# One more group of attention tiles transposed on VectorE and through DRAM, with its surroundings re-timed

## The chip, the cores and the metric

One Trainium2 chip, one core of it. The metric is the device time of one execution in microseconds; the kernel before ran three times, and its median is what the kernel after is set against.

## The reference

Two graph layers over 16 graphs of 1024 nodes and 256 features, in float32. Layer 0 is masked attention of 8 heads, layer 1 is edge attention whose score depends on the kind of edge.

```python
h = relu(layernorm(x))                                  # [16, 1024, 256]
Q, K, V = (einsum('bnf,of->bno', h, W) + bias ...)      # 8 heads of 32
scores = where(adj == 0, -inf, Q @ K.T * 32**-0.5)      # [16, 8, 1024, 1024]
x = x + (nan_to_num(softmax(scores)) @ V) @ Wo.T + bo
h = relu(layernorm(x))
e_k = leaky_relu((h * a_k) @ h.T)                       # k = 0..3
scores = where(adj == k + 1, e_k, -9e15)                # [16, 1024, 1024]
x = x + softmax(scores) @ h
```

## The kernel before, in words

**Tiles, groups, steps.** One graph is one stage of 64 steps (`TILES`). A step is one tile of attention: one head, 128 query nodes, all 1024 keys. Four tiles in a row (four heads, the same nodes) are a group; there are 16 groups, and group g holds tiles 4g to 4g+3. Four groups are a quad. Stage 0 and stage 15 are written out, stages 1 to 14 are a loop. In stage b the edge attention of graph b-1 and the front (norm, projections) of graph b+1 run in the gaps of the attention of graph b.

**One tile.** TensorE (PE) makes the scores of tile s+3 in step s (L1201). VectorE (DVE) masks tile s+2 and takes its least value (L866, which is the heaviest line); each step starts with it, and "step s" below is the stretch from the start of that instruction for tile s+2 to the start of the next one. ScalarE (ACT) takes the exponential of tile s+1 (L591). Then tile s is transposed, and the product with the values follows per group (`values`, L1232, called "av"), which ScalarE copies out (`out_copy`, L616).

**Two ways to transpose.** A plain tile goes through PE (8 transposes, L1213), and its two halves are copied from PSUM by ScalarE (L602) and VectorE (L890). Of the groups in `SWAPPED` (3 to 9 here), the first two tiles go another way: VectorE turns them in blocks of 32 by 32 (`turn`, L878), SyncE (SP) writes them to DRAM in four DMAs of 256 KB (`swap_blocks`, L335) and reads them back in one of 1 MB (L342) in the order that the product wants. The other two tiles of such a group still go through PE, but ScalarE copies both halves (L602, L606), and VectorE copies none.

**SyncE is one queue in program order.** `swap_blocks(b, g)` waits until both tiles of g are turned, issues the four writes, waits until they have landed, waits for av g-1, and issues the read. Every later load or store of the stage stands behind these waits.

**The background.** `background` lists at which step PE makes which other product: `rows` (the transposed row factors of a quad), `h`, `edge` (two per edge tile), `sum`, `front`, `qk`, `value`. `ahead[s]` are made before the transposes of tile s, `behind[s]` after. All of them share two PSUM banks in turn, and PE starts a product only when the product two places earlier in the list has been consumed (`released`). For a `rows` product the consumer is `norm` (L911), a multiplication on VectorE, which also waits until ScalarE has copied out the fourth av of its quad.

**Fronts.** `front_load` reads a part of the next graph's x into the buffer of the row factors once rows 1 has been made; `front_load_x1` reads the rest. VectorE takes their statistics (`front_stats`, L777), aggregates them (L783, L786), GpSimd (POOL) takes the power -0.5 (L524), and VectorE makes the shift from it (`front_shift`, L833). GpSimd's queue is in program order too, and the mask of the last edge tile (`edge_bias`, L518) stands behind that power.

Of the kernel before, what the change touches and what calls it, by code (L numbers as in the profile page):

```python
# [22 lines left out]
QUADS = GROUPS // 4  # L23
# [8 lines left out]
FLAG = 13  # L32
EDGE = 13
AFTER_SUM = tuple(EDGE + 7 + 4 * t for t in range(8))
SWAPPED = tuple(range(3, 10))
BATCH = 4 * 16
TURNED = tuple(HG * g + h for g in SWAPPED for h in range(2))
PLAIN = tuple(t for t in range(TILES) if t not in TURNED)
# [16 lines left out]

def rows_slot(quad):

    return 16 * quad + (19 if 4 * quad + 3 in SWAPPED else 16)


def result_slot(t):
# [65 lines left out]
def two_graph_layers(nc, x, adj, wq, bq, wk, bk, wv, bv, wo, bo, a_cols, y):  # L127
    ctx = ExitStack()
    with ctx:
# [124 lines left out]
        def _(sp):  # L254
# [27 lines left out]
            def edge_adj(o, t, base):  # L282

                if t:
                    sp.wait_ge(g_sel, 2 * SEL * (NT * o + t))
                    settle(sp)
                load_adj(o, t, base + t)
# [62 lines left out]
            def store(o, t):  # L350
                sp.wait_ge(y_made, NT * o + t + 1)
                settle(sp)
                sp.dma_start(y_t[o, t], x1[:, t, :]).then_inc(y_out, 16)
# [11 lines left out]
            def stage(b, later):  # L365
                o, base = b - 1, LOADS * b
                sp.wait_ge(s_mm, TILES * b)
                settle(sp)
                second_stacks(b, 0)
                load_adj(b, NT - 1, base - 1, NT * b + NT - 1)  # L370
                second_stacks(b, 1)
                sp.wait_ge(most_made, NT * (b + 1))
                settle(sp)
                edge_adj(o, 0, base)
                edge_adj(o, 1, base)
                swap_blocks(b, 3)
                edge_adj(o, 2, base)
                swap_blocks(b, 4)
                edge_adj(o, 3, base)
                swap_blocks(b, 5)  # L380
                store(o, 0)
                edge_adj(o, 4, base)
                swap_blocks(b, 6)
                store(o, 1)
                edge_adj(o, 5, base)
                if later:
                    load_xf(b + 1, 3)
                swap_blocks(b, 7)
                store(o, 2)
                edge_adj(o, 6, base)  # L390
                store(o, 3)
                swap_blocks(b, 8)
                if later:
                    front_load(b)
                    sp.wait_ge(y_out, 16 * (NT * o + 4))
                    settle(sp)
                    front_load_x1(b)
                edge_adj(o, 7, base)
                swap_blocks(b, 9)
                store(o, 4)  # L400
                if later:
                    mask_adj(b + 1, 0, base)
                    restore(b)
                store(o, 5)
                if later:
                    mask_adj(b + 1, 1, base)
                store(o, 6)
                if later:
                    mask_adj(b + 1, 2, base)
                store(o, 7)  # L410
                sp.wait_ge(y_out, 16 * NT * (o + 1))
                settle(sp)
                if later:
                    sp.wait_ge(f_tr, 4 * b + 8)
                    settle(sp)
                load_x1(b)
                if later:
                    mask_adj(b + 1, 3, base)
                    first_stacks(b + 1, 0)
                    mask_adj(b + 1, 4, base)  # L420
                    first_stacks(b + 1, 1)
                    mask_adj(b + 1, 5, base)
                    mask_adj(b + 1, 6, base)
# [20 lines left out]
            for t in range(2, NT):  # L444
                sp.wait_ge(most_made, t)
                settle(sp)
                load_adj(0, t, t)
                if t == 2:
                    second_stacks(0, 1)
                if t > 3:  # L450
                    swap_blocks(0, t - 1)
            load_xf(1, 3)
            swap_blocks(0, 7)
            swap_blocks(0, 8)
            front_load(0)
            front_load_x1(0)
            for t in range(NT - 1):
                if t == 1:
# [301 lines left out]
        def _(dve):  # L760
# [255 lines left out]
            def stage(b, earlier, later):  # L1016
                o, base = b - 1, LOADS * b
                ahead, behind = background(earlier, later)
                order = in_order((ahead, behind))
                general = None  # L1020
                made = base - NT if earlier else 0

                def bank(kind, n):
                    return order.index((kind, n), 2) % 2

                def evacuate(kind, n):
                    i = bank(kind, n)
                    if kind == "value":
                        value_add(b, n, i, not earlier)
                    if kind == "out":  # L1030
                        out_add(o, n, i)
                        layer_stats(o, n)
                    if kind == "qk":
                        qk_low(b + 1, n, i)
                    if kind == "h":
                        h_low(o, n, i)
                    if kind == "edge":
                        select(o, n, i, base + n // 2, general)
                        edge_mask(o, n, i, base + n // 2)
                    if kind == "front":  # L1040
                        front_low(b + 1, n, i)

                for s in range(TILES):
                    for t in range(NT - 1):
                        if earlier and s == result_slot(t):
                            result(o, t, pG[bank("sum", t)])
                    if s + 2 < TILES:
                        mask(b, s + 2, not earlier, made)
                    elif later:
                        mask(b + 1, s + 2 - TILES, False, base + NT)  # L1050
                    if earlier and s == result_slot(NT - 1):
                        result(o, NT - 1, pG[bank("sum", NT - 1)])
                    if earlier and EDGE + 2 <= s < EDGE + 2 + 4 * NT and (s - EDGE) % 4 == 2:
                        edge_leaky(o, (s - EDGE - 2) // 4)
                    if earlier and EDGE + 4 <= s < EDGE + 4 + 4 * NT and (s - EDGE) % 4 == 0:
                        t = (s - EDGE - 4) // 4
                        edge_copy(o, t)
                    if earlier and s == 2:
                        norm(o, QUADS - 1, bank("rows", QUADS - 1))
                    for quad in range(QUADS - 1):  # L1060
                        if s == rows_slot(quad) + 1:
                            norm(b, quad, bank("rows", quad))
                    for kind, n in ahead[s - 1] + behind[s - 1] if s and s - 1 not in PROMPT else ():
                        if kind != "edge":
                            evacuate(kind, n)
                    if earlier and s == 4:
                        layer_aggregate(o)
                    for kind, n in ahead[s]:
                        if kind == "edge":
                            evacuate(kind, n)  # L1070
                    if s in TURNED:
                        turn(b, s, not earlier)
                    elif s // HG not in SWAPPED:
                        copy(b, s, not earlier)
                    for kind, n in behind[s]:
                        if kind == "edge":
                            evacuate(kind, n)
                    for kind, n in ahead[s] + behind[s] if s in PROMPT else ():
                        evacuate(kind, n)
                    if s % 16 == 15:  # L1080
                        row_factors(b, s // 16, 4 * b + 8 if later and s > 44 else 4 * b + 4)
                    if earlier and s == 4:
                        layer_shift(o)
                    if earlier and s == 8:
                        general = read_flag(o)
                    if s == 30:
                        flag_rows(b)
                    if later and s in (34, 38, 39):
                        for n in {34: (3,), 38: (2,), 39: (0, 1)}[s]:
                            front_stats(b + 1, n)  # L1090
                    if later and s == 40:
                        front_aggregate(b + 1)
                        front_shift(b + 1)
                    if s == HG * FLAG + HG + 1:
                        flag_cell(b, bank("av", FLAG))
# [371 lines left out]
```

## Time and profile before

| | |
|---|---|
| median of 3 runs | 3795.91 us (3792.12 to 3805.32) |
| the profiled execution's own time | 3792.12 us |
| its span, first to last instruction | 3789.2 us |
| PE busy | 3296.1 us, 87% |
| VectorE busy | 2820.0 us, 74% |
| ScalarE busy | 2452.4 us, 65% |
| GpSimd busy | 1113.5 us, 29% |
| mean granted clock of PE | 0.968 |

The span holds 16 stages, so a stage is some 225 us and a step some 3.5 us. No engine is busy all the time, so the table alone does not say what a step waits for. What moved the time has to be read step by step.

### The profile page before, as it was taken

The page shows a single profiled execution, that of the slowest core. Times are in us where ns is not written, and L with a number is a line of the kernel's source. Part 1 is how long each engine was busy: PE and PEld are TensorE (multiplying, and loading weights), DVE is VectorE, ACT ScalarE, POOL GpSimd, SP SyncE. Part 2 cuts the span into 40 slices and gives each one's busy share as a digit, 9 for nine tenths or more (in the row PEclk, how much of TensorE's full clock was granted, in tenths as well). Part 3 has the DMA queues.
Part 4 walks back from the last instruction along what each step waited for, and adds up shares of the span by engine and source line. Part 5 has one row for each costly group of instructions (what it writes and reads, how often), then busy time and mean ns, then how long its engine had stood idle before and what let it go on. Part 6 is the DMA issues. An engine that isn't in the chain of part 4 may idle for free. (4 is left out here: it accounts for less than half of the span.)

```text
span 3789.2 us, 95892 instructions
## 1 busy us (share of the span) xinstructions
PE 3296.1 (87%) x32304; PEld 2721.5 (72%) x32304; DVE 2820.0 (74%) x5398; ACT 2452.4 (65%) x4548; POOL 1113.5 (29%) x568
## 2 busy tenths in 40 slices
PE   5688989989898998989988898898989989898975
PEld 4476767777777776767777777786777777776764
DVE  4667777777878777777787878777777877877752
ACT  4566666767667576666766667576766757666541
POOL 1132332323233242322323233242322324233212
PEclk8899999999999999999999999999999999999988
DMA  5644646455454654546455454655546465464501
GB/s 131 193 126 129 169 114 186 126 162 161 127 162 123 199 140 134 168 111 190 126 161 158 120 169 121 202 142 150 159 118 173 125 193 155 120 174 113 166 28 42
DMA packets 307768, 546.23 MB, mean 144 GB/s; under 512 B 35520, under 2 KB 200640, under 8 KB 290752
## 3 DMA queue, kind: packets, MB, share of 16 engines
q1 hardware_dynamic: 307136, 538.32, 51.5%
q8 instruction: 333, 5.46, 0.6%
q14 instruction: 299, 2.45, 0.2%
HBM read 286.53 MB, written 134.22 MB: 111 GB/s over the span
## 5 line engine op out<-in xcount | busy, mean ns | idle before, releaser
L866 DVE CUSTOM_DVE_ANT_0 sm<-ps,bias 128x1024 f32<-128x1024 f32 x1024 | 1246.2, 1217 | 77.5 <-issue 27.5
L591 ACT ACTIVATE sm<-sm,mn 128x1024 f32<-128x1024 f32 x1024 | 1179.8, 1153 | 92.2 <-DVE mn L866 90.2
L1213 PE MATMUL pT<-ident,sm 128*128 128x128 f32 x6400 | 868.1, 279 | 141.5 <-ACT pt L602 104.7
L1213 PEld LDWEIGHTS pT<-ident,sm 128*128 128x128 f32 x6400 | 735.0, 142 | 321.8 <-ACT pt L602 151.7
L602 ACT COPY pt<-pT 128x512 f32<-128x512 f32 x800 | 465.7, 582 | 731.5 <-PE pT L1213 596.1
L518 POOL TENSOR_SCALAR gbias<-adj_half 128x512 bf16<-128x512 int32 x256 | 493.1, 1926 | 1294.6 <-DVE mn L989 664.3
L1201 PE MATMUL ps<-ks,qs 96*128 96x512 f32 x2048 | 749.6, 447 | 93.8 <-DVE mn L866 90.1
L501 POOL TENSOR_SCALAR bias<-adj_half 128x512 bf16<-128x512 int32 x256 | 492.9, 1925 | 779.3 <-DMA adj_half<-in_adj_dram 718.6
L1232 PE MATMUL pG<-pt,v 128*32 128x128 f32 x16384 | 535.2, 286 | 108.9 <-DMA pt<-bounce 82.5
L1232 PEld LDWEIGHTS pG<-pt,v 128*32 128x32 f32 x16384 | 460.8, 115 | 193.5 <-DMA pt<-bounce 99.1
L890 DVE COPY pt<-pT 128x512 f32<-128x512 f32 x576 | 395.4, 686 | 248.5 <-PE pT L1213 189.3
L1201 PEld LDWEIGHTS ps<-ks,qs 96*128 96x128 f32 x2048 | 346.2, 192 | 192.7 <-DVE mn L866 151.0
L989 DVE CUSTOM_DVE_ANT_0 sm<-pG,gbias 128x512 f32<-128x512 f32 x256 | 176.6, 690 | 316.9 <-PE pG L1146 272.0
L1288 PE MATMUL pG<-h,pt 128*128 128x256 f32 x1680 | 409.3, 379 | 0.0
L1146 PE MATMUL pG<-hh,parts 128*128 128x512 f32 x1024 | 383.1, 416 | 9.5 <-DVE x L1013 6.8
L1288 PEld LDWEIGHTS pG<-h,pt 128*128 128x128 f32 x1680 | 308.8, 189 | 43.6
L878 DVE STREAM_TRANSPOSE turned<-sm 128x1024 f32<-128x1024 f32 x224 | 278.0, 1241 | 8.4 <-DMA bounce<-turned 4.9
L651 ACT ACTIVATE sm<-sm,mnl 128x1024 f32<-128x1024 f32 x128 | 147.2, 1150 | 155.1 <-DVE mnl L1000 154.9
L1146 PEld LDWEIGHTS pG<-hh,parts 128*128 128x128 f32 x1024 | 199.9, 195 | 61.3 <-DVE x L1013 16.9
L1279 PE MATMUL pT<-ident,sm 128*128 128x128 f32 x1024 | 144.0, 287 | 81.8 <-ACT sm L651 64.8
L1146 PE MATMUL pG<-hh,wqk 128*128 128x512 f32 x512 | 193.1, 419 | 14.7 <-DVE hl L791 8.0
L1146 PE MATMUL pG<-hl,parts 128*128 128x512 f32 x512 | 205.4, 401 | 0.0
(102 smaller groups left out, 3616.8 us busy)
## 6 DMA issues: line engine op xcount, KB each, us to landing
adj_half<-in_adj_dram SPq DMA_DIRECT2D x512, 256.0 KB, 3.6
bounce<-turned SPq DMA_DIRECT2D x448, 256.0 KB, 4.2
pt<-bounce SPq DMA_DIRECT2D x112, 1024.0 KB, 5.1
ks<-parts SPq DMA_DIRECT2D x384, 128.0 KB, 2.6
qs<-parts SPq DMA_DIRECT2D x384, 128.0 KB, 2.9
x<-in_x_dram SPq DMA_DIRECT2D x16, 1024.0 KB, 5.7
out_dram<-x SPq DMA_DIRECT2D x128, 128.0 KB, 4.8
wqk<-ks SPq DMA_DIRECT2D x60, 256.0 KB, 4.8
```

The lines of the kernel that those rows point to most:

```text
L501: nc.gpsimd.tensor_scalar(bias[:, node, c * HALF:(c + 1) * HALF], adj_half[:, c, :], 0.0, BIG, ALU.is_equal, ALU.mult).then_inc(adj_used[c ...
L518: nc.gpsimd.tensor_scalar(half, adj_half[:, c, :], 0.5, BIG, ALU.is_lt, ALU.mult).then_inc(adj_used[c], 1)
L591: nc.scalar.activation(sm[:, ring(t), :], sm[:, ring(t), :], ACT.Exp, scale=-1.0, bias=mn[:, t:t + 1], accum_out=den[:, t:t + 1]).then_inc ...
L602: nc.scalar.copy(pt[:, place(t), 0:NT // 2, :], pT[0][:, :].rearrange("p (m n) -> p m n", n=P)).then_inc(pt_made[0], 1)
L866: nc.vector.tensor_tensor_reduce(out=sm[:, ring(t), :], in0=ps[t % 2][:, :], in1=bias[:, node, :], scale=1.0, scalar=3e38, op0=ALU.add, op ...
L878: nc.vector.transpose(turned[:, t % HG, :, :, :].rearrange("p c m j -> p m c j"), sm[:, ring(t), :].rearrange("p (m c j) -> p m c j", m=NT ...
L890: nc.vector.tensor_copy(pt[:, place(t), NT // 2:, :], pT[1][:, :].rearrange("p (m n) -> p m n", n=P)).then_inc(pt_made[1], 1)
L1146: last = nc.tensor.matmul(out, a, c, start=start and i == 0, stop=stop and i == len(terms) - 1)
L1201: last = nc.tensor.matmul(ps[t % 2][:, c * HALF:(c + 1) * HALF], qs[0:ROWS, head, node * P:(node + 1) * P], ks[0:ROWS, head, c * HALF:(c + ...
L1213: last = nc.tensor.transpose(pT[c][:, j * P:(j + 1) * P], sm[:, ring(t), m * P:(m + 1) * P], ident[:, :])
L1232: last = nc.tensor.matmul(pG[i][HD * h:HD * (h + 1), 0:P], v[:, m, o:o + HD], moving, start=(m == 0), stop=(m == NT - 1))
L1288: last = nc.tensor.matmul(out[:, 0:D], edge_home(t, m // 4)[:, m % 4, :], h1[:, m, :], start=(m == 0), stop=(m == NT - 1))
```

## The change

Group 2 joins the groups whose first two tiles take the way over VectorE and DRAM. With that, `av 2` moves from behind step 12 to ahead of step 14, `rows 0` and `rows 1` from steps 19 and 35 to 17 and 33, and their `norm` from the start of step 20 and 36 to the end of step 18 and 34. `front_load` is issued ahead of `swap_blocks(b, 8)`. The four statistics of the front, before at steps 34, 38, 39 and 39, stand at 34, 35, 38 and 39, and the aggregation moves from step 40 to 39, while the shift stays at 40.

```diff
-SWAPPED = tuple(range(3, 10))
+SWAPPED = tuple(range(2, 10))
...
-    return 16 * quad + (19 if 4 * quad + 3 in SWAPPED else 16)
+    return 16 * quad + (17 if 4 * quad + 3 in SWAPPED else 16)
...
                 edge_adj(o, 1, base)
+                swap_blocks(b, 2)
                 swap_blocks(b, 3)
...
+                if later:
+                    front_load(b)
                 swap_blocks(b, 8)
                 if later:
-                    front_load(b)
                     sp.wait_ge(y_out, 16 * (NT * o + 4))
...
-                if t > 3:
+                if t > 2:
                     swap_blocks(0, t - 1)
             load_xf(1, 3)
             swap_blocks(0, 7)
+            front_load(0)
             swap_blocks(0, 8)
-            front_load(0)
...
-                        if s == rows_slot(quad) + 1:
+                        if s == rows_slot(quad) + 1 and 4 * quad + 3 not in SWAPPED:
                             norm(b, quad, bank("rows", quad))
...
                         copy(b, s, not earlier)
+                    for quad in range(QUADS - 1):
+                        if s == rows_slot(quad) + 1 and 4 * quad + 3 in SWAPPED:
+                            norm(b, quad, bank("rows", quad))
...
-                    if later and s in (34, 38, 39):
-                        for n in {34: (3,), 38: (2,), 39: (0, 1)}[s]:
-                            front_stats(b + 1, n)
+                    if later and s in (34, 35, 38, 39):
+                        front_stats(b + 1, {34: 3, 35: 2, 38: 0, 39: 1}[s])
+                    if later and s == 39:
+                        front_aggregate(b + 1)
                     if later and s == 40:
-                        front_aggregate(b + 1)
                         front_shift(b + 1)
```

## Rows read from the trace of the kernel before

**Rows 1.** The page, costliest groups: VectorE's half of the plain copies.

```profile
L890 DVE COPY pt<-pT 128x512 f32<-128x512 f32 x576 | 395.4, 686 | 248.5 <-PE pT L1213 189.3
```

**Rows 2.** Waits of the whole run: total us, times, longest.

```profile
PE pG L1232 <- DMA pt<-bounce: 82.5, 57, 3.3
...
DVE sm L866 <- POOL bias L501: 15.0, 3, 6.3
```

**Rows 3.** Busy time by stretch: header, then the sum over the 14 loop stages.

```profile
core 0: us, PE busy (x) PEld busy (x) DVE busy (x) ACT busy (x) POOL busy (x), PEclk, DMA share, GB/s
...
sum 3168.30, PE 2837.91 PEld 2350.65 DVE 2460.31 ACT 2142.16 POOL 973.82; mean PE 202.71 PEld 167.90 DVE 175.74 ACT 153.01 POOL 69.56
```

**Rows 4.** Stretches: steps 8 to 13, and step 14, of stage 8.

```profile
1888.40:1908.95 20.55, 16.44 (x204) 12.82 (x205) 17.64 (x30) 16.37 (x32) 1.16 (x1) 1.00 0.08 28
...
1908.95:1911.04 2.09, 1.88 (x10) 1.24 (x9) 1.93 (x4) 1.20 (x2) 0.76 (x1) 1.00 0.40 83
```

**Rows 5.** Engines in order of time: stage 8, steps 8 and 9.

```profile
1891.88 1.23 DVE L866 CUSTOM_DVE_ANT_0 sm<-ps,bias 128x1024 f32<-128x1024 f32 x1 [0.80 <-issue]
...
1893.35 0.69 ACT L647 ACTIVATE parts<-pG,nacol 128x512 fp32r<-128x512 f32 x1
```

**Rows 6.** Engines in order of time: stage 8, the way of group 3 over DRAM.

```profile
1908.85 3.54 SPq L335 DMA_DIRECT2D bounce<-turned  x4
...
1915.90 1.25 DVE L878 STREAM_TRANSPOSE turned<-sm 128x1024 f32<-128x1024 f32 x1 [0.31 <-DMA bounce<-turned]
...
1915.97 0.34 SPq L342 DMA_DIRECT2D pt<-bounce  x1
...
1921.87 1.95 PE L1232 MATMUL pG<-pt,v 128*32 128x128 f32 x64 [2.52 <-DMA pt<-bounce]
```

**Rows 7.** The page, DMA issues: count, KB each, median us from issue to landing.

```profile
pt<-bounce SPq DMA_DIRECT2D x112, 1024.0 KB, 5.1
```

**Rows 8.** Engines in order of time: stage 8, steps 18 and 20, after av 3.

```profile
1924.60 0.47 PE L1146 MATMUL pG<-hh,parts 128*128 128x512 f32 x1
...
1925.48 0.28 ACT L616 COPY ot<-pG 128x128 f32<-128x128 f32 x1
...
1926.46 0.69 DVE L989 CUSTOM_DVE_ANT_0 sm<-pG,gbias 128x512 f32<-128x512 f32 x1 [4.11 <-PE pG L1146]
...
1930.64 0.69 DVE L911 TENSOR_TENSOR ot<-pG,ot 128x512 f32<-128x512 f32 x1
```

**Rows 9.** Stretches: step 18 of stages 1 and 8, and summed over 14.

```profile
330.04:338.30 8.26, 8.02 (x83) 7.00 (x84) 1.84 (x3) 2.48 (x5) 1.92 (x1) 0.62 0.68 172
...
1921.12:1927.08 5.96, 5.21 (x83) 4.65 (x84) 1.85 (x5) 2.38 (x5) 1.92 (x1) 1.00 0.86 208
...
sum 94.27, PE 87.78 PEld 77.35 DVE 25.89 ACT 33.93 POOL 26.92; mean PE 6.27 PEld 5.53 DVE 1.85 ACT 2.42 POOL 1.92
```

**Rows 10.** Step 34 of 14 stages summed, and VectorE's statistics in it.

```profile
sum 57.95, PE 57.95 PEld 49.40 DVE 35.15 ACT 33.34 POOL 27.63; mean PE 4.14 PEld 3.53 DVE 2.51 ACT 2.38 POOL 1.97
...
1984.60 0.75 DVE L777 BATCH_NORM_STATS2 st<-sq 128x6 f32<-128x256 f32 x2
```

**Rows 11.** Engines in order of time: stage 8, steps 40 and 41.

```profile
2006.62 1.66 POOL L524 TENSOR_TENSOR rstd<-vpe,mhalf 128x8 f32<-128x8 f32 x1 [19.84 <-DVE vpe L786]
...
2008.32 0.17 DVE L833 SCALAR_TENSOR_TENSOR nmr<-mv,rstd 128x8 f32<-128x8 f32 x1 [1.88 <-POOL rstd L524]
...
2010.92 1.06 PE L1213 MATMUL pT<-ident,sm 128*128 128x128 f32 x8 [2.06 <-issue]
...
2012.47 3.46 PE L1232 MATMUL pG<-pt,v 128*32 128x128 f32 x64
```

**Rows 12.** Stretches: steps 40 and 41 together, stages 2 and 8, and 14 summed.

```profile
643.87:655.02 11.15, 7.24 (x95) 5.51 (x93) 6.22 (x23) 2.97 (x7) 7.24 (x4) 1.00 0.53 170
...
2003.86:2016.62 12.76, 8.86 (x95) 6.74 (x93) 6.22 (x22) 2.97 (x7) 8.72 (x5) 0.87 0.52 167
...
sum 164.10, PE 109.53 PEld 83.27 DVE 87.08 ACT 41.58 POOL 107.99; mean PE 7.82 PEld 5.95 DVE 6.22 ACT 2.97 POOL 7.71
```

## The prediction

> **What bounds the kernel now.** I read the page first: PE is busy 87% of the span and nothing else comes near it. That alone would say "take work off PE". The list of waits corrects it: PE stood still 82.5 us in 57 waits for the tiles that come back from DRAM [rows 2], so the way over DRAM has a price of its own. Then I cut the trace into stages and steps. A loop stage takes 3168.30/14 = 226.3 us [rows 3], and what matters is which wait ends last in each step that the diff touches: steps 8 to 20 and 33 to 41. Steps 8 to 13 take 20.55 us [rows 4], the same within 0.01 in all 14 stages: a fixed chain of ScalarE and VectorE with no DMA in it. Step 18 is the opposite, 8.26 in one stage and 5.96 in another [rows 9]: a wait for DRAM and PE's clock are in it. Steps 40 and 41 end with a wait for VectorE's shift [rows 11, 12].
>
> **What the change takes off and puts on.** Per stage, 16 of PE's transposes go. VectorE loses 4 half-copies of 0.69 [rows 1] and gains 2 turns of 1.25 [rows 6], which is 0.3 less. ScalarE makes 4 half-copies as before, now bunched in steps 10 and 11. SP gains four writes and a read of 1 MB.
>
> **Steps 8 to 13: 0.9 less.** Times here count from 1888.40, the start of step 8 [rows 4]. VectorE's step 8 is mask 1.2, turn 1.25 and the flag read, which shows as 0.80 of "issue" [rows 5]: 3.3, against 3.48 before. ScalarE's first `a` part ended at 1893.35 + 0.69, that is 5.64 [rows 5]. PE made the transposes of tile 8 ahead of it, some 1.0 us (8 of those in [rows 11], 1.06), so it now ends at 4.65. Two low parts on VectorE (of a half-copy's size, 0.69 each [rows 1]) and the turn of tile 9 give 7.2. From there ScalarE sets the pace: from 4.65 it has three exponentials (some 1.25 each with the accumulator's read), three pairs for h (some 1.2) and the four half-copies (some 0.5 each, overlapped), in all 9.1, so the last pair ends near 13.7. VectorE's low parts, the turn of tile 12 and step 13 (3.2 as before) put the start of step 14 at 19.65 instead of 20.55. ScalarE binds, so 16 fewer transposes buy only 0.9. The bounds are 0 (ScalarE is later by 0.9) and 1.8.
>
> **Step 14: 3.1 more.** This is the dearest part. Group 3's way over DRAM: writes issued at 1908.85, read issued at 1915.97, so 7.1 us; read to product 1915.97 to 1921.87, 5.9 us [rows 6]. In that read two loads of the edge mask ran along; the median read lands after 5.1 [rows 7]. For group 2 the writes start at 7.3, the read at 14.4, and nothing else is in the queue, so I take 5.1 and have the tiles at 19.6 (20.4 with 5.9). PE comes to `av 2` at 18.5, and 1.1 us of wait follow. Behind `av 2` stand the transposes of tile 14 and edge product 1, for whose mask VectorE waits. The same sequence in step 18 lasts from 1921.87 to 1927.08, 5.2 us [rows 6, 9]. So step 14 ends at 24.8 and takes 5.15 instead of 2.1 [rows 4]. The bounds are +2.0 (no wait) and +4.6 (the 13.9 us that I allow for a loaded queue, 0.8 over group 3's 13.0). The Trainium skill, "DMA: Bandwidth & Descriptors", section "Bandwidth", has 6.15 us for 1 MB from DRAM; by that figure, an estimate, `av 2` would start at 20.6, step 14 would take 1.0 more, and the whole some 14 us more. The row of this kernel, 5.1 for the same read, decides. Step 16 gains 0.3: the turn of tile 16 waited that long for the writes [rows 6], which now lie further ahead.
>
> **Step 18: 0.9 less; step 34: 2.3 more.** In step 18 the wait for DRAM goes, since group 3 is turned 0.9 earlier and used 2.2 later. A new wait takes its place. `rows 0` now stands just before `av 3`, and two products on, edge 3 may start only when `norm` has run, and `norm` waits for the copy of `av 3`. Before, edge 3 began 1924.60 - 1921.87 = 2.7 after `av 3` began. Now it begins after the copy (1925.48 + 0.28, 3.9 after) and 0.69 of `norm` [rows 6, 8]: 4.6, so 1.9 later. VectorE is held in the same place, for edge 3's mask. Step 18 becomes 5.2 + 1.9 less the 1.3 by which `av 3` starts ahead of it, 5.8; its mean was 94.27/14 = 6.7 [rows 9]. In step 34 the same 1.9 comes without a large wait to replace (its mean was 57.95/14 = 4.1 [rows 10]), and `av 7` is held some 0.4 more by edge mask 10, two places ahead of it: 2.3. Queued behind this is all of VectorE's stage. In steps 20 and 36 the old `norm` goes, 0.5 to 0.6 each.
>
> **Fronts: 2.3 less.** The statistics moved to step 35 cost 0.75 there, where VectorE binds [rows 10]; step 39 gains one pair and loses two, and takes the aggregation: 0.15 more. Step 38 sheds 0.55, the part that `av 8` waited for DRAM in the mean, as step 34's delay covers it. Step 40 is where the gain lies: VectorE waited 1.88 for GpSimd's 1.66 [rows 11]. With the aggregation a step earlier, the power runs under the mask and the copy. That wait and the aggregation go, 2.6 in all, and VectorE's edge copy comes that much sooner; PE's transposes of tile 41 waited 2.06 for it [rows 11]. Then edge product 14 on PE becomes the later one, and 2.1 of the 2.6 reach `av 9`. In 5 of 14 stages steps 40 and 41 took 12.7 instead of 11.15, PE's 64 products lasting 3.46 instead of 1.95 [rows 6, 11, 12]. The gap in front of them goes, so I take 164.10/14 - 9.05 = 2.65. Sum of the fronts: 0.75 + 0.15 - 0.55 - 2.65 = -2.3, with the bounds -1.5 and -3.0.
>
> **PE's clock: 1.0 more.** In step 18 the clock granted in stage 1 was 0.62 on average, so a good part of it lay at the lower level, 1.2 GHz, and the step took 8.26; in stage 8 it was 2.4 GHz throughout and 5.96 [rows 9]. Six of 14 stages were of the first kind, each time after PE had stood through most of 4 us. Now PE's products lie thin between steps 10 and 14: only four scores and edge 0 in 10 us. I take 0.3 of the stages at +1.5 in edge 0 and 0.2 at +2.8 in step 14, 1.0 in the mean. The bounds are 0 and 2.8. Against it speaks that steps 8 to 13, thin as they are already, ran at 1.00 [rows 4].
>
> **The sum** of a loop stage: -0.9 + 3.1 - 0.3 - 0.9 + 2.3 - 1.1 - 2.3 + 1.0 = +0.9. Over 14 stages that is 12 us. The last stage has no fronts and loses some 2. The first has no edge work, but its adjacency loads now stand behind `swap_blocks(0, 2)`; VectorE waited 15.0 us in three waits for such masks [rows 2], one more of some 5 us at tile 16 is given back at tile 20, where the old wait was, and the gain at step 40 is left: -3. In all +11 us. The profiled execution took 3792.1, so 3803; on the median, 3795.9, it is 3807, which I forecast. With 0.3% (11.4 us) as what a measurement can tell from no change, it lies at the edge of "the same".
>
> **Rivals.** *The clock stays up.* The stalls of steps 18 and 41 are what lowered it, and none of their length comes anew. Then the 1.0 goes, and steps 26 and 30 shed some 0.7 of theirs: 1.7 a stage less, -0.8, in all 3784. For it: the clock of 1.00 in steps 8 to 13. *`norm` costs nothing*, the rival on the other side: ScalarE's copy of `av 3` and `av 7` is out before PE has done the transposes behind them, or what is lost is given back in the next wait for DRAM (82.5 us stand there in all, [rows 2]). Then 3.7 a stage go, and 3807 - 52 = 3755. It decides as soon as over half of the 1.9 in each place is hidden. Against it, the copy started 0.9 after edge 3 in the old order [rows 8]. *Group 2 comes back late, and the clock falls* as often as in step 18: 0.8 to 1.5 more wait and 1.2 more of clock, 2.0 to 2.7 a stage, 3840. The Trainium skill's section "HAM oscillation — how this bites in real kernels" of "TensorE: Matmul & The Clock Gate" describes it: DMA waits that let the clock fall each time round. *The fronts give nothing*, because their loads land late or GpSimd is held: 2.65 and 0.4 a stage, 3850.
>
> **The numbers.** My sum 0.40 (of it 0.30 the same, 0.08 slower, 0.02 faster), clock up 0.15 (0.10 faster), `norm` free 0.14 (faster), group 2 late with a low clock 0.25, fronts nothing 0.06 (both slower). That makes faster 0.26, same 0.35, slower 0.39. The likeliest case alone reaches from 3790 to 3822; the range is 3768 to 3845.
>
> **What would show it.** In the trace after: steps 8 to 13 near 19.6; PE waiting 1 to 2 us for `pt<-bounce` before `av 2`, and none before `av 3`; step 14 at 5.2 or above 7 where the clock is low; between `av 3` and edge 3, and `av 7` and edge 11, 4.6 us with PE waiting for `norm` (L911); no wait of VectorE for GpSimd's power, and steps 40 and 41 near 9. It would be wrong if ScalarE's chain in steps 10 to 12 is not what I took it for, or if the way over DRAM is much shorter or longer than 12.3 us.

## The result: 1.5% slower, outside the predicted range

The changed kernel took 3852.53 us (median of 4 runs, 3849.21 to 3860.5) against 3794.01 us before (4 runs, 3786.55 to 3805.32). The ratio is 1.0154, with a 95% interval of 1.0125 to 1.0185. The forecast was 3807 and the range ended at 3845. The profiled execution took 3841.71.

The page of the profile after: the span, parts 1 and 2, of part 3 the queues.

```profile
span 3839.9 us, 95256 instructions
...
PE 3317.8 (86%) x32048; PEld 2735.8 (71%) x32048; DVE 2821.6 (73%) x5366; ACT 2448.7 (64%) x4548; POOL 1113.1 (29%) x568
...
PEclk8899999999999999999999998999999999999987
...
q8 instruction: 346, 5.67, 0.6%
```

PE has 256 matmuls fewer (32048 for 32304) and is busy 21 us longer (3317.8 for 3296.1): whatever was lost, PE ran part of the time at its lower clock. The 14 loop stages summed, in the columns of [rows 3], say how much of it is in the loop:

```profile
sum 3215.84, PE 2857.44 PEld 2364.02 DVE 2462.35 ACT 2138.47 POOL 972.65; mean PE 204.10 PEld 168.86 DVE 175.88 ACT 152.75 POOL 69.47
```

That is 229.7 us a stage for 226.3 [rows 3], +3.4, and 47.5 of the span's 50.7 us. Then each step by itself. The stretches after: steps 8 to 13, step 14, step 18, step 34 and steps 40 and 41 of stage 8, each with the sum of the same stretch over the 14 loop stages.

```profile
1902.64:1922.45 19.81, 13.13 (x134) 9.43 (x138) 17.65 (x28) 15.40 (x29) 1.16 (x1) 0.91 0.48 134
...
sum 275.21, PE 181.67 PEld 128.94 DVE 247.21 ACT 215.57 POOL 16.23; mean PE 12.98 PEld 9.21 DVE 17.66 ACT 15.40 POOL 1.16
...
1922.45:1927.17 4.72, 4.72 (x77) 4.13 (x66) 1.85 (x5) 2.38 (x5) 0.76 (x1) 1.00 0.71 156
...
sum 82.75, PE 81.96 PEld 70.92 DVE 25.85 ACT 33.28 POOL 10.67; mean PE 5.85 PEld 5.07 DVE 1.85 ACT 2.38 POOL 0.76
...
1937.84:1943.80 5.96, 4.26 (x47) 3.46 (x40) 2.54 (x6) 2.38 (x5) 0.76 (x1) 1.00 0.75 166
...
sum 84.21, PE 60.48 PEld 49.20 DVE 35.55 ACT 33.29 POOL 10.84; mean PE 4.32 PEld 3.51 DVE 2.54 ACT 2.38 POOL 0.77
...
1993.89:2000.52 6.63, 4.93 (x52) 4.00 (x45) 3.21 (x8) 2.38 (x5) 2.32 (x2) 1.00 0.87 197
...
sum 92.81, PE 69.08 PEld 55.91 DVE 44.85 ACT 33.28 POOL 30.98; mean PE 4.93 PEld 3.99 DVE 3.20 ACT 2.38 POOL 2.21
...
2018.57:2027.54 8.97, 6.51 (x93) 5.18 (x91) 5.51 (x12) 3.09 (x6) 7.58 (x5) 1.00 0.72 220
...
sum 125.57, PE 91.03 PEld 72.63 DVE 77.20 ACT 43.27 POOL 104.77; mean PE 6.50 PEld 5.19 DVE 5.51 ACT 3.09 POOL 7.48
```

Divide by 14 and compare with [rows 4, 9, 10, 12]: these steps come out much as forecast (the table further down). They do not hold the loss. The comparison of all 64 steps found it where nobody had looked: **steps 0 and 1**, in which no line of the change runs. First the kernel before, stage 8 and the 14-stage sum, then the kernel after (stages 2, 4 and 8, and the sum).

```profile
1859.19:1865.15 5.96, 5.96 (x90) 5.34 (x89) 4.93 (x10) 3.09 (x8) 2.96 (x2) 1.00 0.77 211
...
sum 83.74, PE 83.74 PEld 75.04 DVE 68.95 ACT 43.50 POOL 49.30; mean PE 5.98 PEld 5.36 DVE 4.93 ACT 3.11 POOL 3.52
```

```profile
493.08:505.06 11.98, 10.56 (x98) 8.93 (x99) 5.02 (x10) 3.13 (x7) 3.84 (x2) 0.72 0.64 151
...
955.00:961.74 6.74, 6.33 (x89) 5.47 (x89) 4.92 (x10) 3.05 (x7) 3.84 (x2) 1.00 0.72 185
...
1869.29:1879.37 10.08, 9.37 (x98) 7.73 (x99) 5.02 (x10) 3.15 (x7) 3.84 (x2) 0.83 0.76 184
...
sum 142.61, PE 127.66 PEld 108.21 DVE 69.95 ACT 44.23 POOL 51.80; mean PE 9.12 PEld 7.73 DVE 5.00 ACT 3.16 POOL 3.70
```

Before, these two steps last 5.9 to 6.0 us in every loop stage but the first (6.40). After, they last 10 to 12 us in 11 stages and 6.7 or 7.0 in two. The difference is 142.61 - 83.74 = 58.9 us, more than the whole loss. PE in order of time at that place, before and then after:

```profile
1856.03 1.09 PE L1213 MATMUL pT<-ident,sm 128*128 128x128 f32 x8 [0.32 <-ACT pt L602]
1857.08 0.70 PE L1201 MATMUL ps<-ks,qs 96*128 96x512 f32 x2
1858.22 1.09 PE L1213 MATMUL pT<-ident,sm 128*128 128x128 f32 x8 [0.44 <-ACT pt L602]
```

```profile
1866.10 1.09 PE L1218 MATMUL pT<-ident,sm 128*128 128x128 f32 x8 [0.32 <-ACT pt L604]
1869.71 1.19 PE L1206 MATMUL ps<-ks,qs 96*128 96x512 f32 x2 [2.52 <-issue]
1870.70 1.91 PE L1218 MATMUL pT<-ident,sm 128*128 128x128 f32 x8
1872.54 0.65 PE L1237 MATMUL pG<-pt,v 128*32 128x128 f32 x6
1873.48 1.93 PE L1237 MATMUL pG<-pt,v 128*32 128x128 f32 x58 [0.29 <-issue]
```

Between the transposes of the old stage's last tile (63) and the new stage's scores of tile 3, PE stands 2.52 us, and the view names "issue": it waits for nothing that the profile shows. Afterwards two scores take 1.19 instead of 0.70 and eight transposes 1.91 instead of 1.09. The gap stands in 11 of the 13 turns and lasts 2.52 to 3.56 us. In eight of them the view names VectorE's minimum (`mn`) instead of "issue", but the minimum that these scores need, that of tile 1, had been ready over a microsecond before the gap began (in stage 2 at 489.61, the gap from 490.96 to 494.50). The granted clock of steps 0 and 1 is 0.70 to 0.85 where the gap stands, and part of PE's matmuls behind it run at 1.2 GHz. That place is where PE's program jumps back to the head of its stage loop. A second, smaller gap stands 16 matmuls further on in the last line, 0.29 us, and the two turns without the large gap have only this one (0.41 and 0.68 us). The page has 346 packets on the queue that brings instructions, 16 KB each, and before it had 333: 13 more, one for each turn of the loop.

So the theory: 16 transposes fewer (each a weight load and a matmul, 32 instructions) in the stage body ahead of the loop put the loop's head 32 instructions earlier among the fetched blocks, and from there each jump back needs one block more, for which PE waits. The Trainium skill, "Runtime: NRT & Kernel Launch", section "Instruction fetch mechanics", describes blocks of 16 KiB (256 instructions) and says that a taken branch whose target lies outside the blocks at hand must first fetch it, "an ifetch stall". The traces agree only in part: the packets have that size, but in the kernel before the same jump, back over some 2000 matmuls and as many weight loads, has no wait at all. The rivals: the gap is contention of transfers at the turn, or the attention steps lose the time and the gap only stands where another wait would.

### The profile page after: what moved, and what is told of

Its sections match the earlier page's. It is cut to its first block and busy times, and to the rows that moved or that the text cites. A ratio compares the mean times of both kernels' runs of the same rounds, so it can differ in the third digit from the quotient of the medians.

```text
span 3839.9 us, 95256 instructions
## 1 busy us (share of the span) xinstructions
PE 3317.8 (86%) x32048; PEld 2735.8 (71%) x32048; DVE 2821.6 (73%) x5366; ACT 2448.7 (64%) x4548; POOL 1113.1 (29%) x568
## 5 line engine op out<-in xcount | busy, mean ns | idle before, releaser
L604 ACT COPY pt<-pT 128x512 f32<-128x512 f32 x768 | 446.1, 581 | 810.7 <-PE pT L1218 714.8
L1206 PE MATMUL ps<-ks,qs 96*128 96x512 f32 x2048 | 761.5, 454 | 162.7 <-DVE mn L868 150.8
L1218 PE MATMUL pT<-ident,sm 128*128 128x128 f32 x6144 | 830.5, 279 | 77.7 <-ACT pt L604 54.7
L1218 PEld LDWEIGHTS pT<-ident,sm 128*128 128x128 f32 x6144 | 710.2, 142 | 234.1 <-ACT pt L604 83.4
L1237 PE MATMUL pG<-pt,v 128*32 128x128 f32 x16384 | 545.6, 288 | 75.7 <-DMA pt<-bounce 41.6
L892 DVE COPY pt<-pT 128x512 f32<-128x512 f32 x512 | 351.4, 686 | 249.0 <-PE pT L1218 200.9
L1151 PE MATMUL pG<-hh,parts 128*128 128x512 f32 x1024 | 397.6, 431 | 58.9 <-DVE ot L913 50.7
L880 DVE STREAM_TRANSPOSE turned<-sm 128x1024 f32<-128x1024 f32 x256 | 317.5, 1240 | 4.7 <-issue 3.1
L1151 PEld LDWEIGHTS pG<-hh,parts 128*128 128x128 f32 x1024 | 209.5, 205 | 118.4 <-DVE ot L913 57.8
L1284 PE MATMUL pT<-ident,sm 128*128 128x128 f32 x1024 | 153.2, 298 | 89.5 <-ACT sm L653 63.0
L1151 PE MATMUL pG<-hl,parts 128*128 128x512 f32 x512 | 214.2, 418 | 0.0
L1284 PEld LDWEIGHTS pT<-ident,sm 128*128 128x128 f32 x1024 | 127.7, 153 | 120.6 <-issue 71.6
```

Of the source, the lines that this page charges most:

```text
L604: nc.scalar.copy(pt[:, place(t), 0:NT // 2, :], pT[0][:, :].rearrange("p (m n) -> p m n", n=P)).then_inc(pt_made[0], 1)
L880: nc.vector.transpose(turned[:, t % HG, :, :, :].rearrange("p c m j -> p m c j"), sm[:, ring(t), :].rearrange("p (m c j) -> p m c j", m=NT ...
L892: nc.vector.tensor_copy(pt[:, place(t), NT // 2:, :], pT[1][:, :].rearrange("p (m n) -> p m n", n=P)).then_inc(pt_made[1], 1)
L1151: last = nc.tensor.matmul(out, a, c, start=start and i == 0, stop=stop and i == len(terms) - 1)
L1206: last = nc.tensor.matmul(ps[t % 2][:, c * HALF:(c + 1) * HALF], qs[0:ROWS, head, node * P:(node + 1) * P], ks[0:ROWS, head, c * HALF:(c + ...
L1218: last = nc.tensor.transpose(pT[c][:, j * P:(j + 1) * P], sm[:, ring(t), m * P:(m + 1) * P], ident[:, :])
```

## The experiments

The instruction of no effect in what follows only steps a semaphore; nothing waits for it.

**The changed kernel with the loop's head put back.** In PE's program, ahead of the products behind a step:

```
+                    if s in (11, 12) and True:
+                        for _ in range(16):
+                            settle(pe)
```

> The changed kernel with 32 instructions of no effect (a semaphore stepped and waited for, nothing else) put into each of TensorE's stage bodies, 16 at step 11 and 16 at step 12. They make up in number for the 16 transposes (each a weight load and a matmul, so 32 instructions) that the change takes out of each stage body, so that the loop's head and end stand again where they stood in the kernel before. Nothing of the work is left out. My theory: of the 58 us lost, some 55 are steps 0 and 1 of each loop stage, at the turn of TensorE's loop (4.2 us a stage, 13 to 14 stages), and come from where the loop's instructions lie in the blocks in which they are fetched. Then the gap of 2.5 to 3.6 us ahead of the stage's first scores goes, steps 0 and 1 last 1.75 and 4.2 us as before, and the time is 3790 to 3800 us. Rival one: the gap comes of the DMA load around the turn (SyncE's changed order, share 0.80 against 0.73); then the padding changes nothing and the time stays at 3845 to 3860. Rival two: the loss is in the attention steps 14 and 17 (+3.8 and +1.0 us a stage by the comparison of the traces) and the gap at the turn only stands where another wait would; then the gap goes and another wait of the same size comes, and the time is again 3840 to 3855.

Measured: 3804.72 us, 1.0051 of before (1.0031 to 1.007; before took 3784.46 on this chip). The instructions' queue moved 334 blocks. The sum of steps 0 and 1 over the 14 stages:

```profile
sum 83.42, PE 83.42 PEld 75.06 DVE 68.98 ACT 43.16 POOL 49.62; mean PE 5.96 PEld 5.36 DVE 4.93 ACT 3.08 POOL 3.54
```

PE at the place of the gap in stage 8:

```profile
1850.37 1.09 PE L1218 MATMUL pT<-ident,sm 128*128 128x128 f32 x8 [0.32 <-ACT pt L604]
1851.33 0.70 PE L1206 MATMUL ps<-ks,qs 96*128 96x512 f32 x2
1852.56 1.09 PE L1218 MATMUL pT<-ident,sm 128*128 128x128 f32 x8 [0.53 <-ACT pt L604]
```

The gap is gone, with 512 instructions more to issue and SyncE's order as changed. Of 1.54% lost, 1.03 points came back, some 39 us. That kills contention and "another wait would come" as the main cause. My own forecast of 55 us back was too high: 58.9 us go at the turn, but part of it is spent again in later waits: steps 30, 57 and 60 are 0.7, 0.4 and 0.4 us a stage longer than in the changed kernel.

**Where the padding has to be.** The same edit under another condition, only ahead of the loop (`not earlier`) or only in the loop's body (`earlier`).

> The changed kernel with the 32 instructions of no effect on TensorE's queue in the stage body ahead of its loop only (steps 11 and 12 of the first stage). The loop's head stands where it stood before, its body is still 32 instructions shorter, so its end is 32 nearer. Nothing of the work is left out. If the head's place among the fetched blocks decides, the gap at the turn is gone, some 334 blocks are fetched, and the time is that of the padded kernel less what pads in the body cost: 3795 to 3808 us. If the length of the body decides, 346 blocks and 3845 to 3860 us.

> The changed kernel with the 32 instructions of no effect in the loop's body only. The head stands 32 instructions earlier than in the kernel before, the body is as long. Nothing of the work is left out. If the head's place decides, 346 or 347 blocks are fetched and steps 0 and 1 are longer than 5.95 us by 1.0 to 1.6 us in most stages, as in the kernel before with its loop shifted, or by 4 us and more, as in the changed kernel: 3815 to 3860 us. If the body's length decides, 334 blocks, no gap, 3800 to 3808 us. If the steps are longer by 4 us here too, the changed order of SyncE's loads makes each fetch late; if by 1.0 to 1.6, the longer gap of the changed kernel comes of the loop's shorter body together with its head.

Ahead of the loop only: 1.0036 (1.0018 to 1.0055), 333 blocks, steps 0 and 1 at 5.9 us in all stages but the first. In the body only: 1.0105 (1.0073 to 1.0136), 346 blocks, and steps 0 and 1 of

```profile
sum 103.45, PE 92.00 PEld 79.67 DVE 69.03 ACT 43.20 POOL 50.55; mean PE 6.57 PEld 5.69 DVE 4.93 ACT 3.09 POOL 3.61
```

The place of the head decides whether the block is fetched. With the head in the wrong place, the length of the body goes with how long PE waits: +1.4 us a stage here (103.45 - 83.74 over 14), +4.2 where the body is shorter too. Here only one of the 13 turns has the large gap at the jump, and the other twelve have the small one 16 matmuls behind the head, 0.38 to 1.52 us. Why the jump itself is mostly free here and not there, is open.

**Half the padding**, 16 instructions ahead of the loop.

> The changed kernel with 16 instructions of no effect, half of what makes up the difference, in the stage ahead of TensorE's loop. Nothing of the work is left out. It tells where the edge lies: if the head needs to lie in the block where it lay, and that block begins less than 16 instructions ahead of where the padded one stood, the gap comes as in the changed kernel (346 blocks, 3835 to 3855 us); if it begins between 16 and 32 ahead, there is none (334 blocks, 3795 to 3812 us). A cost that grew smoothly with the shift would give half of the 4.2 us a stage, 3825 us.

Measured: 1.0125 (1.0092 to 1.0158), 346 blocks, steps 0 and 1 summed 142.26 us. It is a step and not a slope: 16 instructions short cost as much as 32 short. The small gap tells where the edge lies. PE in stage 8:

```profile
1886.39 1.20 PE L1206 MATMUL ps<-ks,qs 96*128 96x512 f32 x2 [3.58 <-DVE mn L868]
1887.38 1.70 PE L1218 MATMUL pT<-ident,sm 128*128 128x128 f32 x7
1889.36 0.37 PE L1218 MATMUL pT<-ident,sm 128*128 128x128 f32 x1 [0.28 <-issue]
```

It stands 9 matmuls behind the head (2 and 7), where the changed kernel has it 16 behind (2, 8 and 6). With one weight load to each matmul that is 18 and 32 instructions, near the 16 and 32 by which the head is early. So the gap stays at one place of the program while the head moves, as an edge between two blocks would, and the head of the kernel before lies at or just behind it.

**The kernel before, shifted.** Ahead of PE's first wait:

```
+            for _ in range(224):
+                settle(pe)
             pe.wait_ge(w_in, 16 * 12)
```

> The kernel before with 224 instructions of no effect on TensorE's queue ahead of everything that it does; 224 is 256 less 32, so that its loop stands against the instruction blocks (of 256 instructions, if they are 16 KB) as far shifted as the change shifts the loop's head, and nothing else differs. They run once, while the first loads are under way. Nothing of the work is left out. My theory: the shift alone brings the gap of 2.5 to 3.6 us ahead of the first scores of most loop stages, with no part of the change in it; at up to 4.2 us a stage the time is up to 3850 us; anything over 3815 with the gap in the trace confirms it. If the body's length and not the head's place decides (the body is not shortened here), the gap stays away and the time is 3794 to 3800. Rival (DMA load, or the attention steps): 3794 to 3800, no gap.

Measured: 1.0047 (1.0032 to 1.0063). The blocks were 347. The large gap at the jump was there in two of 13 turns only, not in most as I had expected; the other eleven had the small one, 15 matmuls behind the head, 0.39 to 1.29 us. The first lines are PE's turn in stage 8, the last is steps 0 and 1 summed.

```profile
1871.72 1.09 PE L1215 MATMUL pT<-ident,sm 128*128 128x128 f32 x8 [0.41 <-ACT pt L602]
1872.74 0.41 PE L1234 MATMUL pG<-pt,v 128*32 128x128 f32 x5
1874.09 1.94 PE L1234 MATMUL pG<-pt,v 128*32 128x128 f32 x59 [0.93 <-issue]
```

```profile
sum 106.27, PE 95.39 PEld 82.75 DVE 69.13 ACT 43.56 POOL 48.48; mean PE 6.81 PEld 5.91 DVE 4.94 ACT 3.11 POOL 3.46
```

Nothing of the change is in this kernel, so it shows that place alone brings the block and the wait. Its total does not show it: the 224 instructions held the mask of tile 2, where step 0 of the first stage starts, back from 59.96 to 87.10 us, and yet the loop stages became 225.49 us on average, less than 226.3, since PE waited 56.8 us in all for the tiles from DRAM instead of 82.5 [rows 2] and step 18 lasted 5.09 for 6.73. My bound of 3815 was missed, the gap was not.

**The same, 32 instead of 224 instructions**, which puts the head later instead of earlier.

> The kernel before with 32 instructions of no effect ahead of everything on TensorE's queue: the loop's head stands 32 later, not earlier. They run once and last some 4 us (224 lasted 27 us). Nothing of the work is left out. If the blocks decide and the head stays in the same block, 333 or 334 blocks, steps 0 and 1 of 1.75 and 4.2 us, and 3785 to 3800 us. If any other place than the old one is bad (the old place being tuned, not a block), the gap comes and 3800 us or more with 346 blocks.

Measured: 0.9969 (0.9953 to 0.9984), 334 blocks, steps 0 and 1 at 83.74 us as before. The old place and a later one both do. The number carries a second lesson: a kernel that only issues 32 idle instructions more reads 0.3% faster, since the waits in steps 18, 30 and 38 happen to fall 1.2, 0.7 and 0.5 us a stage shorter, and others longer, 0.9 net. A difference of that size is no evidence for an edit.

**Group 2 alone**, without and with the padding in every stage.

```
-SWAPPED = tuple(range(3, 10))
+SWAPPED = tuple(range(2, 10))
...
+                swap_blocks(b, 2)
                 swap_blocks(b, 3)
...
-                if t > 3:
+                if t > 2:
```

> The kernel before with group 2 added to the groups that the DMA swaps, and nothing else of the change (its rows and norm stay in steps 19 and 20, the statistics and the order of the loads of x stay). TensorE's queue is 32 instructions shorter in the stage ahead of the loop and in the loop's body. Nothing of the work is left out. The place of the loop's code: +4.2 us a stage at the turn, 346 blocks. Group 2's own part: steps 8 to 11 -1.4 us, steps 12 to 14 +3 to +4.5 us where TensorE waits for the swapped tile, step 18 between -0.7 and +1; if runs simply add up, the padded kernel's +0.3 us a stage less the rows' +2.2 and the fronts' -1.7 leaves -0.2 us a stage. So 3784 + 14 x 4.0 = 3835 to 3850 us by my theory. Rival: the swap itself costs what the local steps show, +2.7 us a stage more, 3870 to 3885 us.

> The same as the run with group 2 alone, with the 32 instructions of no effect in every stage body of TensorE (16 at step 11, 16 at step 12). Nothing of the work is left out. No gap at the turn and 334 blocks; what is left of the difference to the kernel before is group 2's own part. If the parts add up, -0.2 us a stage and 3775 to 3790 us. If the local steps 8 to 17 tell (+2.7 us a stage), 3815 to 3830 us. The difference to the run without the padding is 45 to 60 us by my theory and nothing by the rival that the gap is contention of transfers.

Measured: 1.0105 (1.0067 to 1.0142) without, 345 blocks, steps 0 and 1 at 154.96 us summed; with it 0.9981 (0.996 to 1.0001), 333 blocks and 83.46 us. Group 2 costs nothing by itself. It costs 1.2% by its 32 missing instructions. In the padded one the steps up to 17 are 2.9 us a stage longer than before, as the local rival said, but step 18 gives it back. Its 14-stage sum, to be held against 94.27 [rows 9]:

```profile
sum 48.16, PE 48.16 PEld 41.82 DVE 25.85 ACT 33.28 POOL 17.75; mean PE 3.44 PEld 2.99 DVE 1.85 ACT 2.38 POOL 1.27
```

**The rows and norm alone:**

```
-    return 16 * quad + (19 if 4 * quad + 3 in SWAPPED else 16)
+    return 16 * quad + (17 if 4 * quad + 3 in SWAPPED else 16)
...
-                        if s == rows_slot(quad) + 1:
+                        if s == rows_slot(quad) + 1 and 4 * quad + 3 not in SWAPPED:
                             norm(b, quad, bank("rows", quad))
...
+                    for quad in range(QUADS - 1):
+                        if s == rows_slot(quad) + 1 and 4 * quad + 3 in SWAPPED:
+                            norm(b, quad, bank("rows", quad))
```

> The kernel before with only the place of the rows and of the norm changed: rows_slot is 17 in place of 19 for quads whose last tile is in a swapped group, and their norm stands after the turn or copy of its step, as in the changed kernel. Group 2 stays on PE's transposes. Nothing of the work is left out. By the comparison of the traces, steps 20, 26, 30, 36 and 60 are each 0.6 to 0.7 us shorter in the changed kernel and only the moved rows and norm reach steps of groups that both kernels swap. If the move is what shortens them, -2 to -3 us a stage and 3750 to 3768 us; the quad of step 18 costs or gives under 1 us. Rival (the cost of the norm in the step where it now stands, 1.4 to 1.7 us of waiting for ScalarE and then for VectorE, is not paid back): 3794 to 3810.

Measured: 3824.61 us, 1.0111 (1.0092 to 1.0129), no gap at the turn. I had read gains of 0.6 us in steps 20, 26, 30, 36 and 60 as those of the move, and expected a faster kernel. Both that and the rival's mild loss were wrong. Step 34 stands for it, stage 8 and then the sum:

```profile
1992.70:1999.33 6.63, 4.93 (x52) 4.00 (x45) 3.21 (x8) 2.38 (x5) 2.32 (x2) 1.00 0.74 167
...
sum 95.84, PE 72.10 PEld 57.90 DVE 44.85 ACT 33.29 POOL 28.01; mean PE 5.15 PEld 4.14 DVE 3.20 ACT 2.38 POOL 2.00
```

It is 95.84/14 = 6.85 for 4.14 [rows 10], +2.7, steps 17 and 18 add 1.2 and step 26 adds 0.8; 2.2 a stage are left after what steps 20, 30, 36, 37, 38, 57 and 60 give.

**The fronts alone:**

```
-                        for n in {34: (3,), 38: (2,), 39: (0, 1)}[s]:
+                        for n in {34: (3,), 38: (2, 0), 39: (1,)}[s]:
                             front_stats(b + 1, n)
+                    if later and s == 39:
+                        front_aggregate(b + 1)
                     if later and s == 40:
-                        front_aggregate(b + 1)
                         front_shift(b + 1)
```

The statistics of tile 2 stay in step 38 here, where the change has them in 35.

> The kernel before with only the fronts moved: in loop stages the statistics of x tile 0 go from step 39 to step 38, and the aggregate with its rstd exchange from step 40 to the end of step 39, the shift staying at step 40; TensorE's program is the same instruction for instruction. Nothing of the work is left out. My theory: the wait of VectorE on rstd in step 40 goes as it did in the changed kernel (steps 40 and 41 together 11.72 to 8.97 us), and steps 38 and 39 give back under 0.7 us; -2.0 to -2.7 us in each of 14 stages, 3755 to 3767 us, and no gap at the loop's turn. Rival (the fronts give nothing, the time is given back in later steps): 3788 to 3798.

Measured: 3762.5 us, 0.9938 (0.9921 to 0.9955): 22 us faster, the only part of the change that gains. Steps 40 and 41 summed are to be held against 164.10 [rows 12]:

```profile
sum 127.87, PE 93.42 PEld 74.53 DVE 77.17 ACT 42.31 POOL 110.67; mean PE 6.67 PEld 5.32 DVE 5.51 ACT 3.02 POOL 7.91
```

That is 2.6 a stage less. Steps 38 and 39 take back 1.2 together, small gains elsewhere add 0.3, and the stage is 1.7 shorter.

**Group 2 and the fronts, padded ahead of the loop,** with the rows and norm as before.

> The kernel before with group 2 swapped by the DMA, the statistics and the aggregate of the fronts moved as in the run with the fronts alone, the rows and norm left in steps 19 and 20 (and 35 and 36), and 32 instructions of no effect on TensorE's queue in the stage ahead of the loop, so that the loop's head keeps its place. Nothing of the work is left out. If the parts add up: group 2 alone 0.9981 of before, fronts alone 0.9938, together 0.992, which is 30 us under the kernel before, 3755 to 3770 us, faster than both kernels and than the fronts alone by some 5 us. No gap at the turn, 333 or 334 blocks. Rival (what group 2 gives in the steps goes in the fronts, since both put work in the same stretch of steps 34 to 41): as the fronts alone, 0.9938.

Measured: 0.9945 (0.9923 to 0.9966), 3775.78 us against 3792.74, 333 blocks. It beats both kernels, but not the fronts alone, whose interval it overlaps. The product of the parts, 0.992, lies just below its interval, and the rival's 0.9938 inside it: group 2's 0.2%, itself within the noise, does not show up beside the fronts.

## Why the prediction was wrong

The mechanism of the loss was missing from the sum altogether. Us per loop stage, from the rows above and those of before:

| step of the prediction | forecast | measured |
|---|---|---|
| 8 to 13 | -0.9 | 275.21/14 - 20.55 = -0.9, with +0.5 of low clock in step 13 |
| 14, without the low clock | +3.1 | +2.6 (4.7 in stage 8) |
| 18 | -0.9 | 84.21/14 - 6.73 = -0.7 |
| 34 | +2.3 | 92.81/14 - 4.14 = +2.5 |
| 40 and 41 | -2.65 | 125.57/14 - 11.72 = -2.75 |
| 16, 20, 36, and of the fronts 35, 38, 39 | -1.05 | -0.8 |
| clock | +1.0 | +2.2 in steps 14 and 17 |
| steps 26, 30, 37, 57, 60, 61 | none | -2.8 (-1.3 and -2.0 without the gap at the turn) |
| **turn of PE's loop, steps 0 and 1** | **none** | **+4.2** |

**The step that failed** is the first sentence on the change's parts, "Per stage, 16 of PE's transposes go." I took it as work removed and nothing else. A transpose is also two instructions of PE's program, and PE's program has a loop. The runs show what that does: +4.2 us a stage in the changed kernel with the head 32 or 16 instructions too early, nothing with it put back. None of the four rivals was this. The one nearest in time (group 2 late and the clock down, 3840) had another cause. The clock did fall, but the tiles of group 2 were not later than in the sum, and the run with group 2 alone and padded (0.9981) denies that the two together cost the kernel its time.

**Step 14** held in kind. In stage 8 PE waited 0.91 us for the tiles of group 2 where I had 1.1, and the edge mask and the next step followed as worked out:

```profile
1921.96 1.96 PE L1237 MATMUL pG<-pt,v 128*32 128x128 f32 x64 [0.91 <-DMA pt<-bounce]
...
1926.55 0.69 DVE L991 CUSTOM_DVE_ANT_0 sm<-pG,gbias 128x512 f32<-128x512 f32 x1 [2.87 <-PE pG L1151]
...
1927.17 1.22 DVE L868 CUSTOM_DVE_ANT_0 sm<-ps,bias 128x1024 f32<-128x1024 f32 x1
```

**Steps 18 and 34** were right by mechanism and size. `norm` waits for ScalarE's copy, and PE's edge product for `norm`; edge 3 begins 1941.30 - 1936.62 = 4.7 us after av 3 (4.6 forecast):

```profile
1936.62 1.95 PE L1237 MATMUL pG<-pt,v 128*32 128x128 f32 x64 [0.15 <-DVE mn L991]
...
1940.55 0.69 DVE L913 TENSOR_TENSOR ot<-pG,ot 128x512 f32<-128x512 f32 x1 [1.48 <-ACT ot L618]
...
1941.30 0.50 PE L1151 MATMUL pG<-hh,parts 128*128 128x512 f32 x1 [1.70 <-DVE ot L913]
```

But my bookkeeping hid what the move costs. I set step 18's loss off against the end of a DMA wait, and called the step a gain. That wait goes with group 2, not with the rows: with the old rows step 18 fell to 3.44, with the new ones to 6.0. Against the padded run of group 2 alone, some 1.6 of these 2.6 come back in steps 20 and 22.

**The clock** was the right worry at too low a price. Six of 14 stages ran step 14 in 4.6 to 5.1 us and eight in 6.4 to 7.3, and step 17 lasted 4.6 to 5.6 in 12 of 14 stages instead of 3.79, after the thin steps 10 to 13, whose clock in stage 8 fell from 1.00 [rows 4] to 0.91. With step 13 it is 2.7 a stage, next to the upper bound that I had named, 2.8. My reading of step 18, that the clock falls each time after PE has stood through most of 4 us, does not tell the stages apart: before `av 3` PE stood 2.01 us in stage 1, where the granted clock was 0.62, and 2.52 us in stage 8 [rows 6], where it stayed at 1.00 [rows 9].

**The fronts** were right: VectorE waited for the fronts' rstd once, 5.7 us, instead of 34.1 us in 16 waits, and steps 40 and 41 met the forecast within 0.1.

Taken out of the table, the turn would leave 3.4 - 4.2 = -0.8 a stage, where my sum had +0.9. But part of the -2.8 in the later steps came with the turn's wait: with the gap gone these steps give 1.3 (padded in every stage) or 2.0 (padded ahead of the loop), and the loop stages last 226.7 and 227.0 us for 226.3, 0.4 and 0.7 more. The padded kernel, at 3805 on a chip where before took 3784, is 20 us slower; my 3807 stood 11 over before. That my sum comes this near once the turn is mended is partly luck: the clock cost 1.2 more than I had, and steps that I had costed at nothing gave it back.

What stays open: what sets the length of the wait at the turn (1.4, 4.2 or 5.1 us a stage), and why some turns of one kernel have it only at the edge. The loop is built with `hint_back_edge=True` in every kernel here, and no run was made without it. The order of `front_load` and `swap_blocks(b, 8)` was never changed alone; the product of the three parts, 0.9981, 1.0111 and 0.9938, is 1.003, and the change padded ahead of the loop measured 1.0036, so little is left for it.

## What to carry to other kernels

An edit that adds or removes instructions on an engine whose program loops moves the loop's head, and that can outweigh everything that the edit does: compare the number of blocks on the instructions' queue before and after, and look at the turn of the loop, also when no line of the change runs there. Idle instructions ahead of the loop both test for it and mend it. Split a change into its parts and time each: this one held a part that gains 0.6%, one that costs 1.1%, and one that costs nothing but for its place. And give a stall that ends to the edit that ends it, before another edit's cost is set off against it.

## What the runs showed of the hardware

At a loop's back edge PE waited 2.52 to 3.56 us, in 11 of 13 turns, for no result that it still needed, and the 13 extra blocks of 16 KB were the other trace of it: the kernels with gaps at the turn fetched 345 to 347 blocks, those without 333 or 334. The wait begins and ends sharply with the head's place: 16 instructions too early have it in full, the old place and 32 later do not. A second wait of 0.1 to 2.1 us stands at a fixed place of the program, 32 instructions behind the head or some 18 where the head is half as early. The pause also lowered PE's clock: the granted clock of steps 0 and 1 was 0.70 to 0.85 where it struck and 1.00 elsewhere, which made PE's busy time there 9.12 us on average for 5.98. 224 idle instructions of a semaphore step held the start back by 27 us, 0.12 us each, so padding belongs ahead of the loop, where it is paid once.
